# Other tiles for a few pieces of work, and eight more unread matmuls, in an attention and graph kernel

## What was changed

Tiles are reassigned: the last group's k a tile earlier on all three engines, VectorE's low part of its q from tile 55 to 54, the last part of the second graph's last value from tile 55 to 56 on TensorE and its sum from 57 to 56 on VectorE; ScalarE copies the transposed tile 88 in place of tile 68, which falls to VectorE. One unread matmul of 128x512 is issued at each of tiles 63 to 67, and between the first x chunks 5 and 3 unread ones stand in place of 3 and 2. GpSimd makes y before it splits layer weight 0.

```diff
--- before.py
+++ after.py
@@ -257,11 +257,11 @@
     HI_K = {1: 5, 2: 14, 3: at(1, 12), 4: at(2, 12), 5: at(3, 14)}
     LO_K = {1: 5, 2: 15, 3: at(1, 13), 4: at(2, 13), 5: at(3, 15)}
 
-    PE_Q[5], PE_K[5] = (48, 49, 50), (59, 60, 61)
-    HI_Q[5], LO_Q[5], HI_K[5], LO_K[5] = 54, 55, 62, 62
+    PE_Q[5], PE_K[5] = (48, 49, 50), (58, 59, 60)
+    HI_Q[5], LO_Q[5], HI_K[5], LO_K[5] = 54, 54, 61, 61
     PE_V = (tuple(at(1, t) for t in (1, 2, 3)), tuple(at(2, t) for t in (1, 2, 3)),
-            (47, 48, 49), (53, 54, 55))
-    DVE_V = (at(1, 5), at(2, 5), 51, 57)
+            (47, 48, 49), (53, 54, 56))
+    DVE_V = (at(1, 5), at(2, 5), 51, 56)
     PE_V0 = ((5, 5, 6), (6, 7, 7), (8, 8, 9), (9, 9, 10))
     DVE_V0 = (7, 8, 10, 11)
     W_V = (1, 2)
@@ -276,7 +276,8 @@
     DVE_MEANS0, DVE_NORM0 = 68, 70
     PE_FEATURES0 = (71, 72, 74)
     PE_SIDES0 = (76, 80, 83, 86, 89, 92)
-    ACT_EVEN = (60, 64, 66, 68, 76, 82, 86)
+    ACT_EVEN = (60, 64, 66, 76, 82, 86, 88)
+    BLANKS = (63, 64, 65, 66, 67)
     ACT_WEIGHTS = (58, 62, 84)
 
     def stacked_upto(stacked, G):
@@ -463,7 +464,7 @@
             for h in range(DC):
                 if G == 0 and part == 0:
                     if h and w is w_q:
-                        keep_busy(4 - h)
+                        keep_busy((5, 3)[h - 1])
                     pe.wait_ge(x_hi, h + 1)
                 last = nc.tensor.matmul(to[:, :], w[:, s, h, c * P:(c + 1) * P], xs[:, t, h, :],
                                         start=(part == order[0] and h == 0), stop=(part == order[2] and h == DC - 1))
@@ -606,6 +607,12 @@
                     pe.wait_ge(p_lo, DC + 4)
                 transpose_o(G - 1)
 
+
+        def keep_warm(T):
+
+            if T == BLANKS[0]:
+                pe.wait_ge(k_lo, GROUPS)
+            nc.tensor.matmul(ps_w[1][:, :], xs[:, 0, 0, 0:P], xs[:, 0, 0, :], start=True, stop=True)
 
         def features(k, c):
 
@@ -759,6 +766,8 @@
             if T >= HG:
                 transpose_p(T - HG)
             share(T)
+            if T in BLANKS:
+                keep_warm(T)
             if T in PE_FEATURES0:
                 features(0, PE_FEATURES0.index(T))
             for s, first in enumerate(PE_SIDES0):
@@ -1634,11 +1643,11 @@
         for c in range(DC):
             split_x(1, c)
         build_bias(1, range(NT))
-        layer_weight_lo(0)
 
         pool.wait_ge(normed, DC)
         pool.wait_ge(xn_loaded, NB * 16)
         nc.gpsimd.tensor_tensor(y[0][:, :, :], att[:, :, :], y[0][:, :, :], ALU.add).then_inc(y_ready, 1)
+        layer_weight_lo(0)
         layer_weight_lo(1)
         inverse_std0(0)
         layer_weight_lo(2)
```

## What the kernel has to compute

```python
q, k, v = (split_heads(x @ W + b) for W, b in ((Wq, bq), (Wk, bk), (Wv, bv)))     # 12 heads of 32
scores = q @ k^T / sqrt(32) + beta * adj;  scores = where(adj > 0, scores, -9e15)
x = layernorm(x + softmax(scores) @ v)                                            # x is (16, 512, 384)
h = x
for l in range(2):
    u = where(upper triangle or diagonal, h @ (h Wl^T)^T, h @ (h Wr^T)^T) / sqrt(384)
    e = exp(u) * adj
    h = relu(layer_norm((e / (sum(e) + 1e-10)) @ (h Wlin^T + b)))
out = layernorm(x + h)
```

## The kernel as it stood

| what | value |
|---|---|
| time, 3 runs | median 322.41 us (320.96 to 338.4) |
| profiled execution | 323.8 us, its slowest core (4) has a span of 322.1 us |
| spans of the cores | 317.2 to 322.1 us, mean granted clock 0.980 (core 4) to 0.995 |
| TensorE busy | 305.5 us, 95% of the span |
| VectorE, ScalarE, GpSimd busy | 232.2, 196.8, 112.2 us |
| the chain that ended last | TensorE 81%, VectorE 8%, issue 3%, DMA 3%, ScalarE 2%, GpSimd 2% |

### Its profile

How to read it: one execution, slowest core, us unless ns; L and a number is a source line. 1 busy time by engine, 2 the same in 40 slices (tenths; PEclk the granted TensorE clock), 3 DMA queues, 4 the chain that set the end, 5 groups by cost and what they waited for, 6 DMA issues and landing times.

```text
span 322.1 us, 5756 instructions; the slowest of 8 cores (317.2 to 322.1 us)
## 1 busy us (share of the span) xinstructions
PE 305.5 (95%) x1973; PEld 258.5 (80%) x1973; DVE 232.2 (72%) x575; ACT 196.8 (61%) x426; POOL 112.2 (35%) x121
## 2 busy tenths in 40 slices
PE   7899999999999978999999989999999999999990
PEld 5679877877787755787788968999889998899990
DVE  1499677887978796776746994456965569659886
ACT  3388988787978988788941363246540265234565
POOL 5179439950000740008140710930007100165045
PEclk9599999999999989999999999999999999999998
DMA  4922683695431249100008400020000000000014
GB/s 120 277 76 61 178 229 92 142 318 123 101 91 48 62 91 311 47 3 1 3 0 234 150 2 0 0 75 0 2 2 0 2 0 0 2 0 1 2 49 147
DMA packets 17916, 24.49 MB, mean 76 GB/s; under 512 B 3296, under 2 KB 11104, under 8 KB 17888
## 3 DMA queue, kind: packets, MB, share of 16 engines
q1 hardware_dynamic: 17312, 24.03, 26.9%
q10 hardware_dynamic: 576, 0.10, 0.2%
HBM read 14.95 MB, written 1.57 MB: 51 GB/s over the span
## 4 chain that ended last, share of the span: by engine, by line
PE 81%; DVE 8%; issue 3%; DMA 3%; ACT 2%; POOL 2%; SPq 0%; POOLq 0%; DVEq 0%; ACTq 0%
PE bank L652 14%; PE bank L500 12%; PE bank L721 10%; PE bank L703 9%; PE bank L468 9%; PE bank L677 7%; PE bank L516 7%; PE bank L493 6%; PE bank L475 3%; DMA x_raw<-in_xT 2%; DVE sm L1105 1%; PE bank L696 1%; PE bank L628 1%; DVE stats L1140 1%; PE bank L731 1%
## 5 line engine op out<-in xcount | busy, mean ns | idle before, releaser
L840 ACT ACTIVATE sm<-sm,least 128x512 f32<-128x512 f32 x96 | 69.5, 725 | 10.0 <-DVE least L1105 9.1
L1105 DVE CUSTOM_DVE_ANT_0 sm<-bank,bias 128x512 f32<-128x512 f32 x96 | 64.7, 682 | 11.4 <-PE bank L493 10.6
L500 PE MATMUL bank<-ident,sm 128*128 128x128 f32 x384 | 59.1, 277 | 2.5 <-DVE pT L1114 0.9
L500 PEld LDWEIGHTS bank<-ident,sm 128*128 128x128 f32 x384 | 46.6, 142 | 17.7 <-issue 5.6
L493 PE MATMUL bank<-k_stack,q_stack 96*128 96x512 f32 x96 | 41.9, 436 | 0.0
L468 PE MATMUL bank<-xs,weights 128*128 128x512 f32 x108 | 34.1, 435 | 2.2 <-ACT xs L813 2.2
L1114 DVE COPY pT<-bank 128x512 f32<-128x512 f32 x41 | 28.1, 686 | 10.9 <-PE bank L500 10.9
L848 ACT COPY pT<-bank 128x512 f32<-128x512 f32 x48 | 27.7, 578 | 10.6 <-PE bank L500 10.4
L1543 POOL TENSOR_TENSOR weights<-x_raw,weights 128x1152 fp32r<-128x1152 f32 x3 | 8.0, 2679 | 61.7 <-ACT weights L866 61.7
L652 PE MATMUL bank<-xs,weights 128*128 128x512 f32 x108 | 29.4, 406 | 0.1
L652 PE MATMUL bank<-hT,weights 128*128 128x512 f32 x108 | 25.7, 394 | 0.9 <-DVE m_left L1181 0.6
(11 more groups left out here) (179 smaller groups left out, 613.2 us busy)
## 6 DMA issues: line engine op xcount, KB each, us to landing
q_stack<-q_hi_part SPq DMA_DIRECT2D x40, 64.0 KB, 2.0
k_stack<-k_hi_part SPq DMA_DIRECT2D x40, 64.0 KB, 2.3
aT<-in_adjT SPq DMA_DIRECT2D x2, 1024.0 KB, 7.6
x_raw<-in_xT SPq DMA_DIRECT2D x6, 256.0 KB, 4.4
y<-in_x SPq DMA_DIRECT2D x2, 768.0 KB, 8.1
q_stack<-q_lo_part SPq DMA_DIRECT2D x20, 64.0 KB, 2.1
bias<-in_adj SPq DMA_DIRECT2D x1, 1024.0 KB, 6.6
k_stack<-k_lo_part SPq DMA_DIRECT2D x16, 64.0 KB, 2.0
```

What stands on the lines that cost most here:

```text
L500: last = nc.tensor.transpose(ps_t[T % 2][:, m * P:(m + 1) * P], sm[:, T % RING, m * P:(m + 1) * P], ident[:, :])
L840: nc.scalar.activation(tile, tile, ACT.Exp, bias=least[:, T % RING:T % RING + 1], scale=-1.0, accum_out=sums[G % 2][:, n, j:j + 1]).then_i ...
L1105: nc.vector.tensor_tensor_reduce(out=sm[:, T % RING, :], in0=ps_s[T % 3][:, :], in1=bias[u][:, t // HG, :], scale=1.0, scalar=BIG, op0=ALU ...
```

## On the chip

Run time went down by 0.64%.

The changed kernel took 319.82 us (median of 10 runs, lowest 319.02) against 321.01 us for the kernel before (median of 10, lowest 319.91). The ratio is 0.9936, 95% interval 0.991 to 0.9961: 0.64%, or about 2.1 us, faster. Ratios, and the medians over cores further down, leave out the few executions that were disturbed as a whole (one die at over 340 us).

The account below looks back on a forecast made before the run. It took TensorE's lost clock to limit the start and VectorE to set the pace around tiles 60 to 70. 1 + 0.7 + 0.75 + 0.1 - 0.3, about 2.2 us, was taken as 1.7: 320.7 us, range 318.4 to 322.8.

Parts of the forecast that it names:

- the start: Before the second x chunk: three more unread matmuls shorten TensorE's idle time and can keep its clock; 1 us off the slowest core.
- the moved copy: Transposed copy of tile 68 leaves ScalarE; the feature cast behind it at 127.25 us could start only 0.1 us earlier.
- the q and value parts: The q low part and value part move inside a stretch where TensorE is full: at most 0.2 us.
- the term for k: Last k low part, before a mask at 112.53 us, falls into VectorE's wait one tile earlier: about 0.7 us on every core.
- the five unread matmuls: Around tiles 60 to 70: 1.2 us of TensorE work, perhaps 0.3 us late, may save 1.5 us; half counted.
- the two clock terms: Gains from keeping TensorE's clock up: 1 us before the second x chunk, 0.75 us around tiles 60 to 70.
- the second place: Around tiles 60 to 70: clock at 0.50 for 3 us costs 1.5 us; half of it, 0.75 us, counted as gain.
- The cost for a core whose chunk had come: Between the first x chunks: three more unread matmuls cost up to 0.7 us where the chunk has already come.
- GpSimd's sum y before its weight split: GpSimd's y comes 2.4 us sooner, but VectorE, not y, is late there: nothing gained.

## Afterwards

### Why the prediction was right, and where its steps missed

Forecast were 320.7 us and a gain of 1.7 us; measured were 319.82 us and a ratio of 0.9936, about 2.1 us. The time, its range and the direction held. The main cause of the gain is that falls of TensorE's granted clock from 1.00 to 0.50 on single cores, at the start and around tile 68, became rare, and two of them no longer came on one core: that is about 1.5 of 2.35 us on the slowest core, beside 0.8 us on every core, which is the earlier k (0.99 us) and the moved copy (0.1 us) less what the q and value parts lost (0.24 us). That the sum came close is in part luck: the term for k was too small, the five unread matmuls neither cost anything nor, beside the early k, gained anything, the loss by the q and value parts was left out, and the two clock terms do not add. Stretches such as "tiles 56 to 68" run from VectorE's mask of the first tile to its mask of the second. The terms of the sum, one by one:

**The clock falls, forecast at 1 us for the start and 0.75 us for the second place.** The sum was near, the account behind it only partly right. In the kernel before, four of eight traced cores ran at clock 0.50 for about 3 us around tile 68, which cost 1.4 us, and two of eight at the start, whose first masks came at 19.9 and 21.0 us, the others' at 16.8 to 18.6 us. The slowest core, which had both, ended at 322.1 us while the fastest ended at 317.2. The spans and mean clocks of every timed run show how often that happens. Below are medians over sets of 10 runs (23 of the kernel before): of all cores' spans, of each run's longest span, and of the times; "both falls" are cores with a mean clock of 0.983 or less, as the one core traced with both had 0.980.

| kernel | both falls | middle core, us | slowest core, us | time, us | kernel before beside it, us |
|---|---|---|---|---|---|
| before | 9 of 184 | 317.7 | 320.7 | 322.4 | |
| changed | 0 of 80 | 316.9 | 318.35 | 320.1 | 322.4 |
| changed, 3 and 2 matmuls at the start | 0 of 80 | 316.95 | 318.9 | 320.6 | 322.2 |
| changed, k back and nothing unread at 63 to 67 | 0 of 80 | 318.1 | 319.2 | 321.0 | 322.4 |
| before, q and value parts moved | 7 of 80 | 318.2 | 321.8 | 323.5 | 323.2 |

The middle core gained 317.7 - 316.9 = 0.8 us, the slowest 320.7 - 318.35 = 2.35 us. The slowest core stood 3.0 us over the middle one before and stands 1.45 us over it now, and by this measure the rarer falls are worth 1.5 us. Cores with both falls were the slowest in 8 of 23 runs of the kernel before, and none came in 472 cores (59 runs) of the kernels in which at least one of the two places was as the change has it. With the start of before put back alone the distance is 1.95 us, with k and the matmuls of the second place put back it is 1.1 us, and with neither place changed 3.6 us. The measure is rough: the changed kernel itself gave 1.1 us in its first set of runs and 1.45 us in the second, and 1.85 us without the five matmuls of the second place. So only the step from 3.0 and 3.6 us down to 1.1 to 1.95 us is clear, and not the order among the latter. The two terms do not add: the forecast summed them, 1 us for the one and a halved 0.75 us for the other, where either place alone gives most of what both give.

**The start: three more unread matmuls keep the clock up.** Right in kind, not complete. A late start (first mask behind 19.8 us) showed on 4 of 8 traced cores with no unread matmul between the chunks, on 4 of 32 with 3 and 2 (four kernels' traces), and on 1 of 48 with 5 and 3. By the timed runs, a mean clock of 0.989 or less came on 46 of 80 cores with none, on 17 of 80 with 3 and 2 in the kernel that is otherwise the changed one, and on 8 of 312 with 5 and 3 (four sets of runs). One core with 5 and 3 fell all the same, after 1.79 us of idle time. The clock, and not only the late chunk, makes the start late: of two cores with the same start and idle times of 2.35 and 2.15 us before the second chunk, the one that kept its clock had its first mask 8.92 us behind the idle time, and the one that fell 11.64 us. The cost for a core whose chunk had come, forecast at up to 0.7 us, is small beside the spread: the first mask came at 17.1 to 18.2 us on the six cores without a fall with 3 and 2, and at 17.4 to 19.1 us with 5 and 3. In time, the three matmuls make 320.6 - 320.1 = 0.5 us once the second place is as the change has it, not the 1 us forecast; the two were measured on different chips, with ratios of 0.9964 and 0.9944 to the kernel before whose intervals overlap, so the 0.5 us are not shown as a gain.

**The five unread matmuls at tiles 63 to 67: missed.** Forecast were 0.3 us of cost and half of 1.5 us of gain. They cost nothing, with early k (9.38 us for tiles 61 to 68 with and without them) and with late k (10.73 and 10.73). Added alone to the kernel before they leave none of eight cores with a fall, where four had one; but taken out of the changed kernel they leave none either, where k is early. Over all traces the fall around tile 68 came on 5 of 24 cores where k was late and these matmuls absent, and on 0 of 64 where either was in place. Within the 24, the kernel before had 4 falls in 8 and the two with the q and value parts moved had 1 in 16. The timed runs do not bear out that those parts make falls rarer: with them alone moved, 7 of 80 cores had both falls, against 8 of 96 of the kernel before on the same chip. What the order of y and the copy of tile 68 do to the falls stays open.

**k a tile earlier, forecast at 0.7 us: right in mechanism, too small.** It measured 0.99 us on every core, by putting it back alone: tiles 56 to 68 took 16.65 us and not 15.66. 0.66 us is the low part of k, which stood in front of a mask while VectorE had idled 1.75 us shortly before; 0.33 us, not in the sum, is that TensorE began its product with v at tile 62 sooner.

**The q and value parts, forecast at "at most 0.2 us", its sign unsaid, and not in the sum: they cost time.** Moved alone in the kernel before they lost 0.24 us between tiles 16 and 68 (71.34 against 71.10 us). They gain 0.17 us up to tile 56 (54.69 against 54.86 us), in front of which the last value part no longer stands, and lose 0.41 us between tiles 61 and 68 (10.74 against 10.33 us); why they lose it there is not shown. That is why the change as a whole has 0.75 us up to tile 68 and not 0.99.

**The copy of tile 68 moved from ScalarE to VectorE, forecast at 0.1 us: right in size.** Tiles 68 to 75 took 10.85 us in each kernel that copied tile 68 by ScalarE, and 10.75 in each that did not. The copy was not put back alone; the order of y, put back alone, left 10.75.

**GpSimd's sum y before its weight split, forecast as nothing: right.** With the old order put back tiles 61 to 68 took 9.38 to 9.40 us, as in the changed kernel.

### What to carry to other kernels

When the metric is the slowest of many cores, compare the spread of the cores before and after, not only the slowest: here the middle core gained 0.8 us and the slowest 2.35 us, and the two had different causes. Mending one of two places with clock falls can bring most of what mending both brings, as the time is set by the worst of eight cores and a core with both falls was the worst. A small piece of work that stands behind an engine's long wait can be worth its full length when moved in front of that wait (here 0.66 us), and marks that come once per tile show it to a hundredth of a microsecond where the time needs many runs.

### What the runs showed of the hardware

- The same TensorE work can keep its clock on one core and lose it on another: 2.77 us busy in 4 and 0.56 in the next 1 us led to clock 0.50 on one core of the kernel with only the q and value parts moved, and to 1.00 on the seven others. The Trainium skill (TensorE: Matmul & The Clock Gate, What's actually happening) calls the chip's watch on activity free-running, not started with the kernel. By that rule such a difference between cores is to be expected, and the eight cores agree; where the watch stood on each, no run here shows.
- The length of one idle time does not tell whether the clock falls: falls at the start followed 1.33, 1.77, 1.79, 2.15, 2.38, 2.40 and 2.93 us without a matmul, and cores with 1.29, 1.30, 1.47, 1.68 and 2.35 us kept their clock.
- The granted clock of a stretch can read 1.00 on a core that runs at half rate: 12 matmuls took 5.44 us (0.45 us each) where 16 take 3.82 us (0.24 us each), and that core's first twelve had taken 0.46 us each too. The durations of one form of matmul are the surer sign.
- Five matmuls of 128x512 put in TensorE's idle time moved VectorE's masks by no more than 0.02 us.
